# A graph and expert kernel: the one-hot matrices of the edge stage compared tile by tile with a number per lane

## The chip, the core and the metric

The kernel runs on one core of one Trainium2 chip, in one launch. The metric is the device time of that launch in microseconds (us). Five engines work beside each other on the core, each through its own list of instructions, in order: TensorE (PE in the profile, its weight loads PEld), VectorE (DVE), ScalarE (ACT), GpSimd (POOL) and SyncE (SP). They wait for each other by semaphores.

## The reference

A layer norm, a graph attention layer over 6,250 nodes and 106,250 edges (sorted by destination) with 8 heads of 32 columns, its own layer norm and ELU, a residual, then a second layer norm, a mixture of 8 experts (the best 2 for each node) and another residual:

```
hh = (x @ W).reshape(n, H, D)
s_src = einsum('nhd,hd->nh', hh, a_src);  s_dst = einsum('nhd,hd->nh', hh, a_dst)
scores = leaky_relu(s_src[src] + s_dst[dst], 0.2)
m = segment_max(scores, dst);  e = exp(scores - m[dst])
denom = segment_sum(e, dst);  alpha = e / denom[dst]
out = segment_sum(hh[src] * alpha[:, :, None], dst).reshape(n, H * D) + x
out = elu(layernorm(out) * gamma + beta)
...
for e in range(E):
    h = gelu(xf @ W1[e] + b1[e], approximate=False)
    out = out + w_dense[:, e:e + 1] * (h @ W2[e] + b2[e])
```

All of it is float32.

## The kernel before

Three stages follow each other, each with its own block of engine programs. `node_stage` normalises x, multiplies by W and writes a table of rows (256 columns of hh and 8 scores) to DRAM. `edge_stage` does the attention. `merged_stage` does the norms, the gating and the experts.

The change lies in `edge_stage`. The sorted edges are cut into 832 tiles of 128 edges, one edge to a lane (partition), and these into 52 batches (`NB`) of 16 tiles (`TB`). Two buffers (`b`) of a batch each hold the gathered rows `G` and the one-hot matrices `S`; both lie in one piece of SBUF that the profile calls `region`. For each tile:

- POOL gathers 128 rows of the table with one indirect DMA (L563). Before every second tile of batch i it waits on `acc_ready` until PE has done with the same two tiles of batch i-2, whose buffer it writes.
- DVE makes the tile's one-hot matrix S: lane e gets 128 numbers, 1.0 at the column of the edge's destination relative to the tile's first destination (`rel`), 0.0 elsewhere. `iota_f` holds the numbers 0 to 127 on every lane. This is step `TURN` of `front` (L680), once for four tiles: 128 x 512 elements. S has 129 columns; the last one (L679) marks the edges of the tile's last destination.
- PE turns S over (L784, as bfloat16), ACT copies it out of PSUM (L603), and PE multiplies the copy by destination scores (L794) into `psD`.
- At step `SCORE` DVE reduces those (L691), makes marks `kz` (L695), waits until all 16 gathers of the batch have landed and adds the source scores (L699), and scales (L704); PE turns `z` over (L798). Scans on DVE (L711, L720, L730, L732) find the segment maxima, ACT takes exp (L607), PE turns the weights over (L809, L811), ACT copies them (L612, L613), and DVE multiplies the gathered rows by them, four tiles at a time (`STRETCH`, L751).
- PE multiplies each tile by its S (L825, six passes: two halves of 128 rows and one of 8), DVE passes the partial sum of a segment from tile to tile (L761, L768), and ACT copies the tile's result out of one of four PSUM slots (L627).

What sets the order on an engine is a table, `PLACES`: each step has a place in tiles relative to the first tile of the batch that it serves, and `run` weaves these steps between the tiles of the batch in work:

```
"dve": {(TURN, 0): -28.5, (TURN, 1): -24.0, (TURN, 2): -22, (TURN, 3): -17, (SCORE, 0): -12, ...
...
"pe": {(TURN, 0): -27, (TURN, 1): -21, (TURN, 2): -16, (TURN, 3): -14, ...
```

The loop over batches is a loop on the chip (`eng.Fori`, two batches to a turn), so a column that depends on the batch is addressed through a register, which the engine's queue works out just ahead of the instruction.

Of the kernel before, what the change touches and what calls it, by code (L numbers as in the profile page):

```python
# [8 lines left out]
ALU = mybir.AluOpType  # L9
# [3 lines left out]
P = 128  # L13
# [11 lines left out]
TB = 16  # L25
# [26 lines left out]
class Link:  # L52
# [9 lines left out]
    def wait(self):  # L62
        self.eng.wait_ge(self.sem, self.base + self.n)
# [290 lines left out]
QT, QE = TB // 4, P // 4  # L354
# [43 lines left out]
def edge_stage(nc, table, sdst, srcT, dstT, dst_prev, firsts, lasts, acc, spare, slot_rows, blank_rows):  # L398
# [5 lines left out]
    with ExitStack() as ctx:  # L404
        def sb(name, shape, dt=F32):
            return ctx.enter_context(nc.sbuf_tensor(name, shape, dt))
# [4 lines left out]
        def sem(name):  # L411
            return ctx.enter_context(nc.semaphore(name))
# [6 lines left out]
        iota_f = sb("iota_f", [P, 5, P])  # L419
# [8 lines left out]
        rel = sb("rel", [P, ET])  # L428
# [12 lines left out]
        S = spare[:, 2 * TB * ROW:2 * TB * (ROW + C1)].rearrange("p (b t n) -> p b t n", b=2, t=TB)  # L441
# [39 lines left out]
        S_made = sem("S_made")  # L481
# [21 lines left out]
        def tiles(i):  # L503
            return bass.ds(i * TB, TB)
# [133 lines left out]
        def _(dve):  # L638
# [30 lines left out]
            def front(i, b, q, step, c):  # L669
# [2 lines left out]
                    link.base, link.n = SETUP + i * FRONT_LINKS, 0  # L672
                if step == TURN:

                    q = bass.ds(i * TB + c * QT, QT)

                    wait(dve, acc_ready, TB * (i - 2) + (c + 1) * QT)
                    if c == 3:
                        nc.vector.tensor_tensor(S[:, b, :, P], rel[:, tiles(i)], last_rel[:, tiles(i)], ALU.is_equal)  # L679
                    nc.vector.tensor_tensor(S[:, b, c * QT:(c + 1) * QT, 0:P], iota_f[:, 0:1, :].broadcast_to([P, QT, P]),  # L680
                                            rel[:, q][:, :, None].broadcast_to([P, QT, P]),
                                            ALU.is_equal).then_inc(S_made, 1)
                if c > 0 and step in (SCORE, LAST, CARRY, REFER):
                    link.wait()
                if step == SCORE:
# [59 lines left out]
                if step == STRETCH:  # L745
# [3 lines left out]
                    q = slice(c * QT, (c + 1) * QT)  # L749
# [14 lines left out]
            def tile(i, b, t):  # L764
# [3 lines left out]
                nc.vector.tensor_tensor(ends, ends, tmp[:, :, :], ALU.add).then_inc(carried, 1)  # L768

            run(dve, "dve", front, tile, lead)  # L770

        @block.tensor
# [951 lines left out]
```

## Time and profile before

| | |
|---|---|
| median of 3 runs | 2126.81 us (2125.89 to 2136.0) |
| the profiled execution, its own time | 2128.96 us |
| its span, first to last instruction | 2127.2 us |
| mean granted TensorE clock in it | 0.936 |
| busy share of the span | PE 89%, PEld 70%, DVE 61%, ACT 53%, POOL 52% |
| gathers of the edge stage | first at 100.09 us, last at 1178.78 us |
| end of the edge stage's multiplications, start of the next stage's | 1211.6 us, 1214.75 us |

The profile is that of one execution. "Busy" counts the time in which an engine executes something. Register operations, waits and the issue of a DMA by SP are not counted as busy; POOL's indirect DMAs are instructions of POOL and are counted. Duration and idle time of an instruction are given apart: where an instruction's record overlaps the next one's, the distance between two starts is less than the duration. A row of windows gives the stretch, its length, the busy time (and number of instructions) of PE, PEld, DVE, ACT and POOL in it, the granted TensorE clock, the busy share of the DMA engines and GB/s. A row of the timeline gives start, duration, engine, line, operation, what it writes and reads, and in brackets the idle time before it and what ended it; of a wait that had long been met, 0.30 us of POOL's idle time stays, as before a gather that waits for nothing.

### The profile page before, as it was taken

What the parts mean: (1) busy time and instruction counts of PE and PEld (TensorE: products, weight loads), DVE (VectorE), ACT (ScalarE), POOL (GpSimd) and SP (SyncE); (2) the same over time, 40 slices, a digit from 0 to 9 for tenths busy, and PEclk for the clock granted to TensorE, in tenths of its full rate; (3) what the DMA queues carried; (4) which work ended last, traced back from release to release, by engine and by line L of the source; (5) the groups of instructions that cost most, each with busy time, mean ns of one, the idle gap of its engine ahead of it and who ended that gap; (6) DMA issues with size and microseconds to landing.
All of it is one profiled execution on the core that took longest, in us unless ns stands there. A gap on an engine that the chain in (4) does not pass through costs nothing. (4 is left out here: it accounts for less than half of the span.)

```text
span 2127.2 us, 52763 instructions
## 1 busy us (share of the span) xinstructions
PE 1883.1 (89%) x13147; PEld 1497.8 (70%) x13147; DVE 1302.1 (61%) x5059; ACT 1136.5 (53%) x2408; POOL 1098.9 (52%) x1132
## 2 busy tenths in 40 slices
PE   6559989999899998999898735999999999999898
PEld 4436656666666665666666424999999999999897
DVE  5347768777777777777777575556555555433122
ACT  3336656566666666666665543555545455543232
POOL 1277777777777777777777111333332333332122
PEclk9869999999999999999999856999999999999999
DMA  5454444444444444444444256998988989888785
GB/s 165 132 118 116 110 114 113 113 115 112 111 114 111 114 114 110 115 114 110 113 114 108 73 183 161 210 209 209 209 192 200 209 199 212 204 195 189 171 179 110
DMA packets 347603, 312.21 MB, mean 147 GB/s; under 512 B 237001, under 2 KB 289929, under 8 KB 347197
## 3 DMA queue, kind: packets, MB, share of 16 engines
q1 hardware_dynamic: 280689, 164.69, 35.2%
q0 software_dynamic: 60144, 138.34, 25.6%
q10 hardware_dynamic: 6620, 7.48, 1.1%
q8 instruction: 58, 0.95, 0.2%
q14 instruction: 92, 0.75, 0.1%
HBM read 270.66 MB, written 41.67 MB: 147 GB/s over the span
## 5 line engine op out<-in xcount | busy, mean ns | idle before, releaser
L563 POOL DMA_INDIRECT region<-table,idx x832 | 811.8, 976 | 273.7 <-issue 223.3
L627 ACT COPY region<-psA 128x384 f32 x832 | 567.0, 682 | 373.7 <-DVE tmp L761 313.5
L825 PE MATMUL psA<-region 128*128 128x129 f32 x3328 | 609.6, 308 | 2.5 <-DVE region L751 2.1
L825 PEld LDWEIGHTS psA<-region 128*128 128x128 f32 x3328 | 462.7, 201 | 70.8 <-issue 31.0
L1076 POOL DMA_INDIRECT out<-ys,node x105 | 166.3, 1584 | 547.4 <-DVE ys L1495 503.9
L1609 PE MATMUL psH_x<-xsT,region 128*128 128x128 f32 x3360 | 400.5, 278 | 19.1 <-DMA region<-in_ffn_W 19.1
L1609 PEld LDWEIGHTS psH_x<-xsT,region 128*128 128x128 f32 x3360 | 391.0, 194 | 25.3 <-DMA region<-in_ffn_W 16.4
L1243 ACT ACTIVATE region<-psH_x,b1T 128x128 f32<-128x128 f32 x840 | 236.5, 372 | 288.8 <-PE psH_x L1609 288.3
L1622 PE MATMUL psY<-region 128*128 x1680 | 379.8, 379 | 0.0
L1622 PEld LDWEIGHTS psY<-region 128*128 128x128 f32 x1680 | 311.5, 190 | 37.7
L825 PE MATMUL psA<-region,Eb 128*8 128x129 f32 x1664 | 334.0, 284 | 0.0
L1491 DVE TENSOR_TENSOR yb<-psY,b2b 128x256 f32<-128x256 f32 x105 | 44.6, 425 | 392.5 <-PE psY L1622 392.5
L751 DVE TENSOR_TENSOR region<-region,psE 128x1024 f32<-128x1024 f32 x208 | 251.0, 1207 | 1.8
L768 DVE TENSOR_TENSOR psA<-psA,tmp 128x6 f32<-128x6 f32 x832 | 139.1, 167 | 104.4 <-PE psA L825 76.6
L825 PEld LDWEIGHTS psA<-region,Eb 128*8 128x8 f32 x1664 | 81.0, 87 | 107.4 <-issue 14.3
L761 DVE TENSOR_TENSOR tmp<-psA,XK 128x6 f32<-128x6 f32 x832 | 136.8, 164 | 22.1 <-DVE psA L768 0.3
L1064 POOL DMA_INDIRECT slot_rows<-xall,pos x98 | 100.0, 1021 | 92.5 <-DVE pos L1432 65.1
L680 DVE TENSOR_TENSOR region<-iota_f,rel 128x512 f32<-128x512 f32 x208 | 143.4, 690 | 5.7 <-issue 4.2
L603 ACT COPY ST<-psS 128x512 bf16<-128x512 bf16 x208 | 122.2, 587 | 40.3 <-PE psS L784 38.8
L784 PE MATMUL psS<-ident_b,region 128*128 128x128 bf16 x832 | 84.4, 225 | 31.8 <-DVE region L680 30.2
L784 PEld LDWEIGHTS psS<-ident_b,region 128*128 128x128 bf16 x832 | 48.2, 100 | 80.4 <-issue 41.5
L798 PE MATMUL psD<-ident_e,z 128*128 128x128 f32 x52 | 18.7, 359 | 81.5 <-DVE z L704 81.5
(215 smaller groups left out, 1633.8 us busy)
## 6 DMA issues: line engine op xcount, KB each, us to landing
region<-in_ffn_W SPq DMA_DIRECT2D x420, 256.0 KB
xs<-slot_rows SPq DMA_DIRECT2D x420, 32.0 KB
sdw<-sdst SPq DMA_DIRECT2D x832, 6.0 KB
region<-table,idx POOLq DMA_INDIRECT x832
region<-in_ffn_W SPq DMA_DIRECT2D x8, 1024.0 KB, 9.8
xr<-in_x SPq DMA_DIRECT2D x12, 512.0 KB, 5.5
out<-xr SPq DMA_DIRECT2D x12, 512.0 KB, 5.5
table<-row SPq DMA_DIRECT2D x5, 924.0 KB
```

The lines of the kernel that those rows point to most:

```text
L563: nc.gpsimd.indirect_dma_start(G[:, b, t, :], None, table, bass.IndirectOffsetOnAxis(idx[:, b, t:t + 1], 0)).then_inc(gathered[b], 16)
L627: nc.scalar.copy(acc[:, :, bass.ds(values[0][t % QT], P)], columns(t)[:, :, 0:P]).then_inc(acc_copied, 1)
L680: nc.vector.tensor_tensor(S[:, b, c * QT:(c + 1) * QT, 0:P], iota_f[:, 0:1, :].broadcast_to([P, QT, P]), rel[:, q][:, :, None].broadcast_t ...
L751: nc.vector.tensor_tensor(rows, rows, psE[:, c * QT * H:(c + 1) * QT * H].rearrange("p (t h) -> p t h", t=QT) [:, :, :, None].broadcast_to ...
L761: nc.vector.tensor_tensor(tmp[:, :, :], columns(t + SLOTS - 1)[:, :, P:P + 1].broadcast_to([P, 3, 2]), XK[:, b, t, :, :], ALU.mult).then_i ...
L768: nc.vector.tensor_tensor(ends, ends, tmp[:, :, :], ALU.add).then_inc(carried, 1)
L784: last = nc.tensor.transpose(psS[:, (t % QT) * P:(t % QT + 1) * P], S[:, b, t, 0:P].bitcast(BF16)[:, 1:2 * P:2], ident_b[:, :])
L825: last = nc.tensor.matmul(out, lhs, S[:, b, t, :], start=True, stop=True)
L1076: nc.gpsimd.indirect_dma_start(out, bass.IndirectOffsetOnAxis(node[:, i % 4, :], 0), ys[:, b, :], None, bounds_check=N - 1, oob_is_err=Fal ...
L1243: done = nc.scalar.activation(hT[:, b, m, :], psH[:, n, (m - n * MH) * P:(m - n * MH + 1) * P], ACT.Gelu, bias=b1T[:, bass.ds(e * KF + m, 1)])
L1609: done = nc.tensor.matmul(psH[:, n, (m - n * MH) * P:(m - n * MH + 1) * P], w1s[:, b, k, m * P:(m + 1) * P], turned[:, k, :, :], start=(k ...
L1622: done = nc.tensor.matmul(psY[:, b, 0:D], hT[:, b, m, :], w2[:, m, bass.ds(e * D, D)], start=(m == 0), stop=(m == KF - 1))
```

## The change

One compare over four tiles, whose two inputs are both tensors in SBUF (`iota_f` broadcast over the tiles, and `rel` broadcast along each tile's 128 columns), becomes four compares over a tile each. In these `iota_f` is the only tensor input, and the lane's number comes as a scalar operand of one column of `rel`. The semaphore is raised by the last of the four. The values are the same.

```diff
                 if step == TURN:
 
-                    q = bass.ds(i * TB + c * QT, QT)
-
                     wait(dve, acc_ready, TB * (i - 2) + (c + 1) * QT)
                     if c == 3:
                         nc.vector.tensor_tensor(S[:, b, :, P], rel[:, tiles(i)], last_rel[:, tiles(i)], ALU.is_equal)
-                    nc.vector.tensor_tensor(S[:, b, c * QT:(c + 1) * QT, 0:P], iota_f[:, 0:1, :].broadcast_to([P, QT, P]),
-                                            rel[:, q][:, :, None].broadcast_to([P, QT, P]),
-                                            ALU.is_equal).then_inc(S_made, 1)
+                    for t in range(QT):
+                        last = nc.vector.tensor_scalar(S[:, b, c * QT + t, 0:P], iota_f[:, 0, :],
+                                                       rel[:, bass.ds(i * TB + c * QT + t, 1)], None, ALU.is_equal)
+                    last.then_inc(S_made, 1)
```

On DVE this is the place inside the loop before the second quarter of a batch is made, ahead of L720 and L751. Before:

```order
L680 ISA
L680 TENSOR_TENSOR region<-iota_f,rel 128x4x128
L63 REGISTER_ALU
L720 ISA
L720 SCALAR_TENSOR_TENSOR Cb<-kc,Cb,psC 8x16
L751 TENSOR_TENSOR region<-region,psE 128x4x256
```

And with the change (lines after the edit are one lower):

```order
L679 ISA
L679 TENSOR_SCALAR region<-iota_f,rel 128x128
L679 ISA
L679 TENSOR_SCALAR region<-iota_f,rel 128x128
L679 ISA
L679 TENSOR_SCALAR region<-iota_f,rel 128x128
L679 ISA
L679 TENSOR_SCALAR region<-iota_f,rel 128x128
L63 REGISTER_ALU
L719 ISA
L719 SCALAR_TENSOR_TENSOR Cb<-kc,Cb,psC 8x16
L750 TENSOR_TENSOR region<-region,psE 128x4x256
```

Nothing else moves: each compare stands where its quarter stood, with a register row of its own ahead of it.

## Rows read from the trace of the kernel before

**Rows 1.** Windows: edge stage, its end, the rest; busy us of each engine, clock
```profile
100.00:1180.00 1080.00, 960.97 (x7111) 658.56 (x7112) 805.51 (x2947) 667.35 (x1166) 811.85 (x832) 0.93 0.47 113
1180.00:1215.00 35.00, 28.40 (x173) 18.62 (x172) 18.61 (x85) 19.78 (x32) 1.59 (x11) 0.95 0.07 10
1215.00:2127.00 912.00, 829.92 (x5560) 770.05 (x5559) 434.75 (x1860) 412.37 (x1096) 268.27 (x215) 0.94 0.83 192
```

**Rows 2.** Groups of instructions: the gather and the compare; busy, mean ns, idle before
```profile
L563 POOL DMA_INDIRECT region<-table,idx x832 | 811.8, 976 | 273.7 <-issue 223.3
L680 DVE TENSOR_TENSOR region<-iota_f,rel 128x512 f32<-128x512 f32 x208 | 143.4, 690 | 5.7 <-issue 4.2
```

**Rows 3.** Timeline of POOL: start, duration, idle before; pace, a pause, its first two gathers
```profile
100.09 1.40 POOL L563 DMA_INDIRECT region<-table,idx  x1 [5.96 <-DMA idx<-in_srcT]
101.80 3.48 POOL L563 DMA_INDIRECT region<-table,idx  x1 [0.31 <-issue]
...
390.84 0.95 POOL L563 DMA_INDIRECT region<-table,idx  x1 [0.30 <-issue]
394.15 0.94 POOL L563 DMA_INDIRECT region<-table,idx  x1 [2.36 <-issue]
...
1178.78 0.95 POOL L563 DMA_INDIRECT region<-table,idx  x1 [0.30 <-issue]
```

**Rows 4.** Who waited for whom, whole span: us in total, times, longest
```profile
DVE z L699 <- DMA region<-table,idx: 67.6, 36, 9.7
```

**Rows 5.** The gather's line: durations min/median/max in ns
```profile
L563 POOL DMA_INDIRECT region<-table,idx x832: 940/946/3484, 100.1 to 1178.8; - x167
```

**Rows 6.** Timeline of POOL: two stretched gathers, two that are not
```profile
335.88 1.31 POOL L563 DMA_INDIRECT region<-table,idx  x1 [0.30 <-issue]
...
452.44 1.43 POOL L563 DMA_INDIRECT region<-table,idx  x1 [0.30 <-issue]
...
1008.26 0.95 POOL L563 DMA_INDIRECT region<-table,idx  x1 [0.30 <-issue]
```

**Rows 7.** Timeline of DVE at those gathers
```profile
335.67 0.69 DVE L680 TENSOR_TENSOR region<-iota_f,rel 128x512 f32<-128x512 f32 x1
336.28 0.23 DVE L720 TENSOR_TENSOR_SCAN Cb<-kc,Cb,psC 8x16 f32<-8x16 f32 x1
...
452.36 0.68 DVE L680 TENSOR_TENSOR region<-iota_f,rel 128x512 f32<-128x512 f32 x1
...
1008.33 0.69 DVE L680 TENSOR_TENSOR region<-iota_f,rel 128x512 f32<-128x512 f32 x1
```

**Rows 8.** Timeline of DVE: compares and products with a number per lane, and what follows
```profile
94.22 0.42 DVE L647 TENSOR_SCALAR hx<-iota_f,head 128x384 f32<-128x384 f32 x1
94.56 0.23 DVE L648 TENSOR_SCALAR hsel<-iota_f,head 128x8 f32<-128x8 f32 x1
...
1591.09 0.35 DVE L1495 TENSOR_SCALAR ys<-yb,gate 128x256 f32<-128x256 f32 x1
1591.36 0.15 DVE L1478 COPY node<-side 128x1 int32<-128x1 int32 x1
```

**Rows 9.** Timeline of POOL at the last of these
```profile
1589.97 0.96 POOL L1064 DMA_INDIRECT slot_rows<-xall,pos  x1 [0.30 <-issue]
1591.24 1.04 POOL L1064 DMA_INDIRECT slot_rows<-xall,pos  x1 [0.30 <-issue]
```

**Rows 10.** One line of DVE: durations min/median/max in ns
```profile
L695 DVE TENSOR_SCALAR kz<-other x52: 209/216/221, 114.7 to 1180.0; 128x128 f32<-128x128 f32 x52
```

**Rows 11.** Timeline of DVE before two waits; the register row's cost
```profile
1013.10 0.68 DVE L680 TENSOR_TENSOR region<-iota_f,rel 128x512 f32<-128x512 f32 x1
...
1014.44 0.22 DVE L695 TENSOR_SCALAR kz<-other 128x128 f32<-128x128 f32 x1
...
1016.53 0.29 DVE L699 TENSOR_TENSOR z<-region,sd_e 128x128 f32<-128x128 f32 x1 [1.88 <-DMA region<-table,idx]
...
1025.03 0.16 DVE L761 TENSOR_TENSOR tmp<-psA,XK 128x6 f32<-128x6 f32 x1
1025.38 0.69 DVE L680 TENSOR_TENSOR region<-iota_f,rel 128x512 f32<-128x512 f32 x1 [0.19 <-issue]
```

**Rows 12.** Timeline of PE over the turn of a batch, wait for DVE, wait for z
```profile
1013.84 0.40 PE L784 MATMUL psS<-ident_b,region 128*128 128x128 bf16 x4 [0.48 <-DVE region L680]
...
1017.21 0.33 PE L798 MATMUL psD<-ident_e,z 128*128 128x128 f32 x1 [2.15 <-DVE z L704]
...
1018.52 1.23 PE L825 MATMUL psA<-region 128*128 128x129 f32 x4
...
1022.31 0.39 PE L825 MATMUL psA<-region,Eb 128*8 128x129 f32 x2
```

**Rows 13.** Windows of one batch each, from z to z: busy us, clock
```profile
332.60:351.70 19.10, 18.44 (x144) 12.52 (x142) 15.78 (x60) 13.58 (x25) 14.53 (x16) 1.00 0.48 114
...
455.80:475.90 20.10, 18.95 (x138) 13.18 (x138) 15.77 (x59) 12.73 (x23) 15.23 (x17) 0.92 0.49 118
475.90:496.60 20.70, 18.58 (x144) 12.52 (x142) 15.66 (x59) 13.61 (x25) 15.82 (x17) 1.00 0.46 111
```

**Rows 14.** Timeline of POOL: the last gather of a batch, the ninth of the next
```profile
1013.26 1.34 POOL L563 DMA_INDIRECT region<-table,idx  x1 [0.30 <-issue]
...
1024.96 0.95 POOL L563 DMA_INDIRECT region<-table,idx  x1 [0.30 <-issue]
```

## The prediction

> **What bounds the kernel now.** I read the windows first. The edge stage takes the 1080 us from 100 to 1180; PE is busy for 961 us of it, POOL for 812 and DVE for 806 [rows 1]. No engine is full by that count, and the most loaded, PE, need not be the bound. The stage after 1215 us has nothing of the change in it, so only the edge stage is asked about.
>
> The group of gathers has its idle time put down almost wholly to "issue", that is to nothing that the profile shows [rows 2]. The timeline of POOL tells why: a gather takes 0.95 us, 0.30 us pass, and the next begins, whether it had a wait or not; only once in 112 gathers is there a pause of 2.1 us more [rows 3]. POOL thus never waits for the rest of the kernel. The proof is the sum: 832 gathers by 1.25 us are 1040 us; 7 such pauses are 15; and the gathers' mean of 976 ns is 30 ns over their median of 946 [rows 2, 5], which over 832 is 25. Together 1080 us, against 1079 from the first gather's start to the last one's [rows 3]. In the other direction DVE waits for gathered rows before `z` in 36 of 52 batches [rows 4]. **POOL's gathers set the pace of the edge stage**, at 1079/52 = 20.7 us a batch, and PE, DVE and ACT follow.
>
> **What the change takes from POOL.** The 25 us of stretching are the only part that DVE can touch. Two gathers of 1.31 and 1.43 us [rows 6] stand beside compares that began 0.21 and 0.08 us before them [rows 7]: the stretched gather is longer by 0.36 and 0.48 us, which is the compare's start plus 0.56 us, less the gather's start (0.35, 0.48). A compare that begins 0.07 us after a gather's start stretches nothing [rows 6, 7]. So POOL needs something at its own start that the compare holds while its 512 elements stream, and does not need it later. Only operations of DVE with two tensors in SBUF show this; long ones with an operand in PSUM (L751) do not. Of the 25 us, the second gather of all has 2.5 [rows 3], and it is the one that the pause falls on; operations such as L689, L732 and L699 have some 2.5; 20 us are L680's. As a check: 208 compares, each catching a gather's start with a chance of 0.51/1.25, for 0.26 us on average, give 22 us.
>
> With the change no compare has two tensors in SBUF. What a short compare with a number per lane does is seen at a product of the same form: one of 256 elements that began 0.15 us before a gather made it 1.04 us long instead of 0.96 [rows 8, 9]. It still holds POOL up, but only while it streams, and it streams fast: after 384 elements the next operation starts 0.34 us later, after 256 elements 0.27 [rows 8], so 128 elements cost 0.07 us, and 0.13 to 0.14 us stay for each instruction. For the new compares that is 832 by 0.07/1.25 = 47 starts caught, for 0.035 us each: 1.6 us. Bounds of this price: nothing, if POOL slips in each time; and, if POOL is kept out over the whole burst of four, which is 0.68 us of hold in place of 0.51, 208 by 0.68/1.25 by 0.34 = 38 us. I take the lower, by the row of the product, which is the same kind of operation; the 38 stay for the range.
>
> **What it adds to DVE.** Start to start a new compare takes 0.07 + 0.13 = 0.20 us, four take 0.80, against 0.61 for one old compare (335.67 to 336.28) [rows 7, 8]. Each has a register row ahead of it; the queue works it out while the engine is busy. Four bursts a batch make 0.76 us, 40 us over the stage. Upper bound for one: 0.35 us, the distance from L761 to L680 where the old compare was held up by "issue" [rows 11]; then four cost 1.40, and a batch 3.2 us more.
>
> What covers it is the slack of everything behind POOL. A batch in which PE ran at full clock and did not wait long for z took 19.1 us [rows 13], against POOL's 20.7 now and 20.3 later; 1.2 us are to spare. Of DVE's four bursts two lie in PE's way, as far as I see: the one before L689, for which PE already waits 0.48 us [rows 12], and the one before L720 and L751, which delays the products of two tiles and with them ACT's copies. So PE's need grows by 0.4 us to some 19.5. The cover also costs less than it seems: PE's long wait for z (2.15 us) is followed by multiplications at 1.23 us in place of 0.71 [rows 12], and batches alternate between a granted clock of 1.00 and 0.92 [rows 13], that is, part of the stretch at 1.2 GHz instead of 2.4, which costs 1.3 to 1.4 us. With less waiting for z there is less of that. The other guard is POOL's own wait for the buffer: the ninth gather of a batch began at 1024.96, 2.3 us after PE's last pass over the tile whose buffer it waits for (to 1022.70) [rows 12, 14]. POOL would feel a lag of the others only beyond 2.3 us. If this cover were gone, each further microsecond a batch would cost 52.
>
> **The sum**, against the profiled execution's own 2128.96 us (1.8 over its span): less 20 of stretching, plus 1.6 of new stretching: 2110.5. The three runs' median is 2.2 below that execution, so **2109 us** in their terms, 0.8% less. The work after the last gather (1179.7 to 1211.6) holds no compare and stays. About 0.5% (11 us) is what a measurement of this kernel can tell from no change.
>
> **Rival 1: POOL is held up more, not less.** A rule of the Trainium skill's pages speaks against this change; first the row. L695, an operation of 128 elements with one tensor input, takes 216 ns, 209 to 221 over all 52 [rows 10], and the one at 1014.44 ran inside the gather of 1013.26, whose excess of 0.39 us the compare at 1013.10 accounts for alone (0.40 by the count above) [rows 11, 14]. So here neither DVE nor POOL waited for the other in the middle of an instruction. The Trainium skill, "SBUF — State Buffer", section "Who interferes with whom", says that VectorE in a mode that takes both ports and GpSimd exclude each other for a whole instruction, and that descriptors cannot be written meanwhile. By that rule the sum would be another. As a mechanism of this kernel: if each of the 832 compares stopped POOL for its 0.07 us wherever it falls in a gather, that is up to 58 us, and 58 - 20 = 38 us more in all; if POOL is kept out over bursts, 38 - 20 = 18 us more. It decides as soon as the new stretching passes 20 us. Price 2147, for the bounds' 18 to 38 us. For it: one stretched gather beside a product [rows 9]. Against it: L695.
>
> **Rival 2: DVE and PE become the bound.** The compare might not stream two elements at a time with an address from a register, or pay for its register row: 0.27 to 0.35 us for each. Then DVE has 1.9 to 3.2 us more a batch, the half of it on PE's way, and PE's need is 20.1 to 20.7 us, with a loss of clock in some batches of 1.4. POOL would wait for buffers, and a batch takes some 21.2 us against 20.7: 52 by 0.5 = 26 us more, 2153 at worst; halfway 2135. For it: PE's cover is only 1.2 us. Against it: L647, the same operation with the same inputs, streams fast [rows 8].
>
> **Rival 3: the gain is eaten by phases.** DVE's work is locked to POOL's through z, so L689 or the compares may come to lie on a gather's start in every batch: 52 by 0.13 us, and some waits for buffers. Time 2119, within 0.5%.
>
> **How the numbers follow.** My forecast has 0.66, rival 3 0.16, rival 1 0.09 and rival 2 0.09. The range, 2103 to 2134 us, takes in the forecast (all of the 25 us gone at the low end), rival 3 and the lower half of the two slow rivals. Faster by over 0.5%: 0.67. Within: 0.17. Slower: 0.16.
>
> **What would show it.** In the changed kernel's profile the gathers' mean falls from 976 ns to about 953, the first and last gather lie some 1061 us apart, and POOL still shows 0.30 us before each; DVE's group of compares has 832 entries of some 0.29 us, whose starts in a burst lie 0.20 us apart. Rival 1 shows as gathers of 1.0 us and more in number; rival 2 as idle time of POOL over 0.30 us put down to PE, and as fewer batches in which L699 waits for the gather. I would be wrong outright if the gathers got shorter and the stage did not.

## The result, and the profile after

| | before | changed |
|---|---|---|
| median | 2126.81 us | 2110.61 us (2108.62 to 2115.09, 6 runs) |
| ratio, with 95% interval | | 0.9923 (0.9905 to 0.9940) |
| span of the profiled execution | 2127.2 us | 2112.0 us |
| first gather to last gather | 1078.7 us | 1060.9 us |
| next stage's first multiplication | 1214.75 us | 1195.24 us |

The kernel became 16 us faster. The edge stage ends 19.5 us earlier in the profiled execution; of that 15 reach its end, since the last stage took 917 us in place of 912. A second profiled execution of the same changed kernel begins that stage at 1195.14 and spans 2106.2 us, 911 for the same stage, so the 4 us are scatter from one execution to the next and not the change. Of the 19.5 us, 17.8 lie between the first and the last gather, and 1.7 behind the last one: from its start to the next stage's are 34.3 us in place of 36.0.

The groups of the page that answer to [rows 2]:

```profile
L563 POOL DMA_INDIRECT region<-table,idx x832 | 793.2, 953 | 275.1 <-issue 238.1
L679 DVE TENSOR_SCALAR region<-iota_f,rel 128x128 f32<-128x128 f32 x832 | 186.2, 302 | 2.2
```

A gather takes 953 ns on average, 23 less than before: 19 us over 832. The new compares have 43 us more of DVE's busy time (186.2 against 143.4). POOL's idle time has not moved (275 against 274), so it still waits for nobody. The timeline of POOL, which answers to [rows 3]:

```profile
100.13 1.40 POOL L563 DMA_INDIRECT region<-table,idx  x1 [6.43 <-DMA idx<-in_srcT]
101.83 1.92 POOL L563 DMA_INDIRECT region<-table,idx  x1 [0.31 <-issue]
104.06 2.24 POOL L563 DMA_INDIRECT region<-table,idx  x1 [0.31 <-issue]
106.61 0.95 POOL L563 DMA_INDIRECT region<-table,idx  x1 [0.30 <-issue]
...
1000.67 1.02 POOL L563 DMA_INDIRECT region<-table,idx  x1 [0.30 <-issue]
...
1160.98 0.95 POOL L563 DMA_INDIRECT region<-table,idx  x1 [0.30 <-issue]
```

And DVE's timeline beside it (a row of "x4" or "x12" covers so many compares that follow each other at once):

```profile
101.33 2.30 DVE L679 TENSOR_SCALAR region<-iota_f,rel 128x128 f32<-128x128 f32 x12
103.56 0.17 DVE L677 TENSOR_TENSOR region<-rel,last_rel 128x16 f32<-128x16 f32 x1
103.64 1.64 DVE L679 TENSOR_SCALAR region<-iota_f,rel 128x128 f32<-128x128 f32 x8
105.20 0.27 DVE L688 TENSOR_TENSOR other<-dprev 128x128 f32<-128x128 int32 x1
...
1000.21 0.86 DVE L679 TENSOR_SCALAR region<-iota_f,rel 128x128 f32<-128x128 f32 x4
1000.99 0.15 DVE L760 TENSOR_TENSOR tmp<-psA,XK 128x6 f32<-128x6 f32 x1
```

Four compares take 0.78 us to the next operation's start (1000.21 to 1000.99), 0.195 each. The gather of 1000.67 began inside that burst and is 0.07 us longer than 0.95: one compare's hold, not the rest of the burst, which would have been 0.3. It stands for all: no gather in the loop whose start fell among compares is stretched by more than 0.10 us. The reader should also see what the sum did not hold: the second and third gather of the stage, beside 12 and 8 compares that stand back to back, are 0.97 and 1.29 us too long.

### The profile page after: what moved, and what is told of

It is laid out like the page before. It is cut to its first block and busy times, and to the rows that moved or that the text cites. A ratio compares the mean times of both kernels' runs of the same rounds, so it can differ in the third digit from the quotient of the medians.

```text
span 2112.0 us, 53963 instructions
## 1 busy us (share of the span) xinstructions
PE 1862.0 (88%) x13147; PEld 1482.7 (70%) x13147; DVE 1342.1 (64%) x5683; ACT 1134.3 (54%) x2408; POOL 1080.7 (51%) x1132
## 5 line engine op out<-in xcount | busy, mean ns | idle before, releaser
L563 POOL DMA_INDIRECT region<-table,idx x832 | 793.2, 953 | 275.1 <-issue 238.1
L824 PE MATMUL psA<-region 128*128 128x129 f32 x3328 | 590.0, 301 | 13.3 <-ACT region L627 6.3
L824 PEld LDWEIGHTS psA<-region 128*128 128x128 f32 x3328 | 445.9, 195 | 81.5 <-ACT region L627 42.1
L824 PE MATMUL psA<-region,Eb 128*8 128x129 f32 x1664 | 326.5, 278 | 0.0
L679 DVE TENSOR_SCALAR region<-iota_f,rel 128x128 f32<-128x128 f32 x832 | 186.2, 302 | 2.2
L793 PEld LDWEIGHTS psD<-sdw,ST 128*128 128x128 bf16 x832 | 34.8, 97 | 54.4 <-issue 35.2
```

The lines of the kernel that those rows point to most:

```text
L563: nc.gpsimd.indirect_dma_start(G[:, b, t, :], None, table, bass.IndirectOffsetOnAxis(idx[:, b, t:t + 1], 0)).then_inc(gathered[b], 16)
L679: last = nc.vector.tensor_scalar(S[:, b, c * QT + t, 0:P], iota_f[:, 0, :], rel[:, bass.ds(i * TB + c * QT + t, 1)], None, ALU.is_equal)
L824: last = nc.tensor.matmul(out, lhs, S[:, b, t, :], start=True, stop=True)
```

## The experiments

Two theories were set against each other. **A**: POOL's gathers are the bound of the edge stage, and a compare holds POOL up, at a gather's start alone, for as long as it streams with a second tensor in SBUF (or, with a number per lane, fast from SBUF). **B**: the gain is from something else in the new form, such as short instructions or DVE's timing. Beside them stood the question of how much more work DVE can take before PE and POOL wait for it. Ratios are to the kernel before, measured beside each. The burst is the median distance from the first of a quarter's compares to the next operation. A gather that nothing stretches takes 946 ns in some executions and 949 in others, so means of two executions can differ by 3 ns without a cause in the kernel.

| kernel | median us | ratio (95% interval) | gathers' mean ns | burst us |
|---|---|---|---|---|
| changed, again | 2111.51 | 0.9933 (0.9920 to 0.9947) | 953 | 0.79 |
| four tiles at once, from PSUM | 2104.87 | 0.9879 (0.9855 to 0.9903) | 950 | 0.61 |
| the same, again | 2101.96 | 0.9888 (0.9873 to 0.9904) | 946 | 0.61 |
| by tile, two tensors in SBUF | 2114.61 | 0.9929 (0.9907 to 0.9950) | 962 | 0.82 |
| by tile with a number per lane, from PSUM | 2107.79 | 0.9909 (0.9894 to 0.9924) | 952 | 1.04 |
| changed, start from PSUM | 2109.47 | 0.9922 (0.9908 to 0.9935) | 952 | 0.79 |
| one compare more in a burst | 2215.09 | 1.0414 (1.0394 to 1.0434) | 961 | 0.99 |
| the same, shifted | 2110.63 | 0.9926 (0.9910 to 0.9941) | 953 | 0.99 |
| two compares more | 2300.26 | 1.0792 (1.0768 to 1.0817) | 956 | 1.19 |
| every compare twice | 2297.34 | 1.0788 (1.0765 to 1.0812) | 964 | 1.61 |
| no register row | 2206.87 | 1.0385 (1.0367 to 1.0403) | 953 | 0.79 |

**Four tiles at once, with the numbers 0 to 127 in PSUM.** The kernel before with this edit:

```diff
+        iota_p = psE[:, 3 * P:4 * P]
...
+            nc.vector.tensor_copy(iota_p, iota_f[:, 0, :])
...
-                    nc.vector.tensor_tensor(S[:, b, c * QT:(c + 1) * QT, 0:P], iota_f[:, 0:1, :].broadcast_to([P, QT, P]),
+                    nc.vector.tensor_tensor(S[:, b, c * QT:(c + 1) * QT, 0:P], iota_p[:, None, :].broadcast_to([P, QT, P]),
```

> The kernel before, its compare still over four tiles at once, but with the row of numbers 0 to 127 read from a copy in PSUM, so that only one input tensor lies in SBUF. Theory A (a compare holds POOL only through its second tensor in SBUF, at a gather's start): L680's stretching of 20 us vanishes altogether, the gathers' mean falls from 976 to about 950 ns, DVE's burst stays at 0.61 to 0.65 us, the time is 2106 to 2109 us, a little below the changed kernel. Theory B (the gain came from making S in four short instructions, or from something in DVE's timing): mean 976 ns and about 2127 us, as before.

The page's groups, gathers and compares:

```profile
L564 POOL DMA_INDIRECT region<-table,idx x832 | 790.0, 950 | 274.3 <-issue 229.1
L682 DVE TENSOR_TENSOR region<-psE,rel 128x512 f32<-128x512 f32 x208 | 142.9, 688 | 5.3 <-issue 4.0
```

The compare is as long as before (688 against 690 ns) and as coarse, and the gathers' stretching is gone all the same, 976 to 950 ns, and with it more time than the change took. Only where one input lies differs between the two kernels, so what stretches the gathers is the compare's second tensor in SBUF, as A has it. How the change itself took the stretching away, by its operands or by its short instructions, is asked of the next kernel. The timeline of POOL also shows the stage's second gather free of its excess:

```profile
100.59 1.40 POOL L564 DMA_INDIRECT region<-table,idx  x1 [6.12 <-DMA idx<-in_srcT]
102.30 0.96 POOL L564 DMA_INDIRECT region<-table,idx  x1 [0.31 <-issue]
```

So the 2.5 us of the second gather in [rows 3], which the prediction laid to a pause, were the compares' as well. No pause falls there: the seven of the trace come before the 114th gather and each 112th after it.

**By tile, but with two tensors in SBUF.** The edit of the change, with `tensor_tensor` and the lane's number spread over 128 columns:

```diff
+                        last = nc.vector.tensor_tensor(S[:, b, c * QT + t, 0:P], iota_f[:, 0, :],
+                                                       rel[:, bass.ds(i * TB + c * QT + t, 1)].broadcast_to([P, P]), ALU.is_equal)
```

> Four compares over a tile each as in the change, but each still with two tensors in SBUF. Theory A with a hold for each instruction alone (POOL slips in between): 832 compares, each streaming for 0.133 us, catch 832 x 0.133/1.25 = 88 gathers for 0.067 us, 6 us in all; the mean is about 956 ns and the time about 2113 us. If POOL is kept out over a burst instead, its length of some 0.85 us stretches gathers by 30 us or more: mean over 976 ns, 2130 us or more. Theory B (short instructions alone give the gain): the same as the changed kernel, 953 ns and 2110 us.

The mean is 962 ns and the median of this execution 949. Of the 13 ns between them, 11 us in all, the second gather alone has 3.8 and the first 0.5; 6.6 are left, of which 5.6 fall on gathers whose start one of these compares covers, against the 6 that were expected. The second and third gather in POOL's timeline:

```profile
102.32 4.72 POOL L563 DMA_INDIRECT region<-table,idx  x1 [0.31 <-issue]
107.34 0.95 POOL L563 DMA_INDIRECT region<-table,idx  x1 [0.30 <-issue]
```

In the loop POOL does slip in between two short compares, and cutting the compare in four alone brings most of the gain there: the compare's 21 us of stretching in the loop became 6 with the cut, and 3 with the number per lane besides. B was thus wrong on what stretches a gather, but short instructions are the larger part of how the change helps. The median of 2114.6 lies 4 us over the changed kernel's, within the intervals, and the means tell the two apart: 962 against 953.

**The changed kernel with every compare made twice**, the second time into a spare tile (one more `tensor_scalar` ahead of each, into `extra[:, b, c * QT + t, :]`):

> The changed kernel with every compare made a second time into a spare tile: 1664 compares of 0.195 us, bursts of 1.56 us. Theory A: the hold on POOL only doubles, 6 us of stretching in place of 3, mean about 957 ns. Rival 1 of the prediction (a compare stops POOL wherever it falls in a gather): 1664 x 0.07 us x the 0.76 of the time in which a gather runs, 88 us, mean over 1040 ns. For the cover: DVE has 3.1 us more a batch, of which half lies on PE's way by my count, so that PE's need is 21 us against POOL's 20.4: POOL waits for buffers, and the time is about 2140 to 2150 us. If the cover is wider, 2113 us.

```profile
L564 POOL DMA_INDIRECT region<-table,idx x832 | 802.3, 964 | 448.2 <-PE psA L828 242.8
```

The 1664 compares stretch the gathers to 964 ns, far from the 1040 of rival 1. It is more than A's 957, and 6.2 of the 15 us are the stage's second and third gather, 4.27 and 3.82 us long. POOL's idle time rises from 275 to 448 us, and the profile puts it down to PE's passes over the tiles, whose buffers POOL wants: here the others are the bound. The price was well over the expected 2140 to 2150 us: a batch grew by 3.5 us for 3.1 us more of DVE, with the mean granted clock at 0.911 in place of 0.949.

**Two compares more in each four, and one more:**

> The changed kernel with two of each four compares made a second time into a spare tile: 1248 compares, bursts of 1.17 us, 1.56 us a batch more on DVE. Theory A: 4.5 us of stretching, mean about 955 ns; the cover behind POOL still holds (PE's need 20.3 against POOL's 20.4), 2112 to 2118 us. If DVE's work lies in PE's way in all four places: 2130 us or more, with POOL's idle time over 0.30 us put down to PE.

> The changed kernel with one of each four compares made a second time into a spare tile: bursts of 0.98 us, 0.78 us a batch more on DVE. The twice-made compares cost 3.1 us of DVE a batch and the batch got 3.3 us longer, so the cover is thinner than I predicted, and nearly all of DVE's work lies on the path: from some 19.2 us (a late batch of the changed kernel) to 20.0, and POOL at 20.4 still ahead but for the clock. Expected 2113 to 2122 us, with a few waits of POOL for PE. If the cover were as wide as predicted (half of the 0.78 on the path): 2111 us and no waits of POOL.

Both missed, and the first took as long as the double load, which no theory of DVE's work allows. The waits of the kernel with one more, and DVE's timeline at the end of a turn of the loop:

```profile
POOL region L564 <- PE psA L828: 137.4, 147, 3.1
...
DVE tmp L764 <- issue: 77.2, 23, 3.6
```

```profile
719.68 0.55 DVE L683 TENSOR_SCALAR region<-iota_f,rel 128x128 f32<-128x128 f32 x2
720.15 0.16 DVE L771 TENSOR_TENSOR psA<-psA,tmp 128x6 f32<-128x6 f32 x1
723.54 0.17 DVE L764 TENSOR_TENSOR tmp<-psA,XK 128x6 f32<-128x6 f32 x1 [3.23 <-issue]
```

DVE stands still for 3.2 us at the loop's turn, 23 times, and waits for nothing that the profile knows. The queue that brings instructions shows the rest; before and in the changed kernel it had 92 packets:

```profile
q14 instruction: 209, 1.70, 0.3%
```

**The same kernel, shifted** by 64 tiny fills ahead of the loop, which take 1.2 us once (5 were expected):

```diff
+            for n in range(64):
+                nc.vector.memset(shift_e[:, n:n + 1], 0.0)
```

> The kernel with one compare more in each burst took 2215 us, although the compares by tile from PSUM, which load DVE more, took 2108. In its trace DVE stands still for 3.2 us at each turn of the loop, waiting for nothing that the profile shows, and the queue that brings instructions moved 209 packets in place of 92. Here the same kernel has 64 tiny fills ahead of the loop, which move the loop's place in DVE's list of instructions and cost some 5 us once. If the stall comes from where the loop lies in the list, it goes or changes (packets near 92, 2115 to 2122 us without it). If it comes from the length of the loop or from the extra compares, it stays: 2215 us or a little more.

```profile
q14 instruction: 93, 0.76, 0.1%
```

The stall is gone, and 104 us with it: 2110.6 us. The loop itself is the same, so the stall came from where it lies in DVE's list of instructions; one shift was tried. One compare more in each burst thus costs nothing that can be measured, and the unshifted kernels with one and two more tell nothing of DVE's load.

**By tile, with a number per lane, from PSUM.** This loads DVE more than the change does, and by theory A its compares hold nobody:

```diff
+                        last = nc.vector.tensor_scalar(S[:, b, c * QT + t, 0:P], iota_p,
+                                                       rel[:, bass.ds(i * TB + c * QT + t, 1)], None, ALU.is_equal)
```

> Four compares with a number per lane as in the change, but the row of numbers is read from a copy in PSUM. No second tensor and no fast streaming: nothing holds POOL (mean 950 ns), but a compare streams 0.133 us and takes some 0.26 us start to start, 1.05 us a burst, 1.7 us a batch more of DVE than the kernel before. By the thin cover: 18.9 + 1.7 = 20.6 us and lost clock against POOL's 20.3, so POOL waits for buffers and the time is 2120 to 2150 us. If only half of DVE's work lies on the path: 2105 us, as the compare from PSUM over four tiles.

The burst as expected, in DVE's timeline:

```profile
717.19 1.13 DVE L681 TENSOR_SCALAR region<-psE,rel 128x128 f32<-128x128 f32 x4
718.24 0.23 DVE L721 TENSOR_TENSOR_SCAN Cb<-kc,Cb,psC 8x16 f32<-8x16 f32 x1
```

But the thin cover, which I had come to believe in after the kernels with more compares, did not show: 2107.8 us, POOL's idle time 274 us. What is left of the cover shows in who waits for gathered rows. The waits of DVE's step z on the gathers, of this kernel and of the changed one; before it was 67.6 us, 36 times [rows 4]:

```profile
DVE z L700 <- DMA region<-table,idx: 13.4, 8, 6.9
```

```profile
DVE z L698 <- DMA region<-table,idx: 47.4, 38, 9.1
```

At 1.05 us a burst z seldom has to wait for a gather: DVE nearly keeps POOL's pace. I read that as a cover almost used up, which still holds.

**The changed kernel and the first PSUM kernel side by side:**

> The changed kernel itself, beside the others of this call: 2110 us, gathers' mean 953 ns.

> The compare over four tiles from PSUM again, on the same chip as the changed kernel: 4 to 6 us under it, of which 5 us are stretching that the changed kernel still has (2.3 us of it at the stage's start), 2105 us.

2111.5 against 2102.0 us, ratios 0.9933 and 0.9888 whose intervals do not meet: the older coarse compare, fed from PSUM, beats the change. With mean and median at 946 ns its gathers behind the first are stretched by nothing any more. The difference was expected at 4 to 6 us; it is 6.0 between the two profiled executions and 9.5 between the medians, and the other 3.5 have no account here.

**Where POOL gets in.** In the changed kernel's loop each compare has a register row ahead of it; at the stage's start none has. Two kernels ask about that. In the first a quarter's four numbers are copied one step ahead, so that the scalars lie at a fixed place:

```diff
+                    nc.vector.tensor_copy(relq[:, (c + 1) % 2, :],
+                                          rel[:, bass.ds(i * TB + (c + 1) * QT, QT)]).then_inc(rel_made, 1)
...
+                                                       relq[:, c % 2, t:t + 1], None, ALU.is_equal)
```

> In the changed kernel's loop each compare has a register row ahead of it and POOL slips in between two compares; at the stage's start, where the addresses are constants and 12 and 8 compares stand back to back, its second and third gather were stretched by 0.97 and 1.29 us, far over one compare's hold. Here a quarter's four numbers are copied into a fixed place one step ahead (one copy of 128 x 4 a quarter), so that the four compares of the loop have no register row between them. If POOL gets in only through the gap that the row leaves: bursts of 0.73 us, a start in them held to the burst's end, some 30 us of stretching in place of 3, mean 985 ns, about 2135 us. If the gap has nothing to do with it: mean 953 ns and 2110 to 2113 us.

The gathers' mean is 953 ns and the burst 0.79 us, as with the rows: the row neither costs time nor lets POOL in. Its 2207 us are laid to the stall at the loop's turn (208 packets of instructions, 83 us of idle time of DVE put to "issue"); no shifted version of it was run. In the second the compares of the first two batches read from PSUM:

> The changed kernel, but the compares of the first two batches, which stand back to back at the stage's start, read the row of numbers from a copy in PSUM. If those compares are what stretched the second and third gather (by 0.97 and 1.29 us), both take 0.95 us now, the stage's last gather begins 2.3 us earlier, and the time is 2108 us. If it is the first use of something: unchanged, 2110 us.

Its second gather, in POOL's timeline:

```profile
99.75 1.40 POOL L564 DMA_INDIRECT region<-table,idx  x1 [5.87 <-DMA idx<-in_srcT]
101.46 0.96 POOL L564 DMA_INDIRECT region<-table,idx  x1 [0.31 <-issue]
```

So the compares at the start did it. Its first gather lies at 99.8 and its last at 1158.3, 2.3 us less apart than the changed kernel's; the median, 2109.5 against 2110.6 us, lies within the interval. Why POOL is kept out through several compares there, and only by one of four in the loop, stays open. It is not that they stand back to back with constant addresses. The shifted kernel with one compare more has them so as well, but they begin after its second gather has begun; its timelines of POOL and of DVE:

```profile
101.83 0.97 POOL L565 DMA_INDIRECT region<-table,idx  x1 [0.31 <-issue]
103.10 0.95 POOL L565 DMA_INDIRECT region<-table,idx  x1 [0.31 <-issue]
104.35 1.02 POOL L565 DMA_INDIRECT region<-table,idx  x1 [0.30 <-issue]
105.68 0.96 POOL L565 DMA_INDIRECT region<-table,idx  x1 [0.30 <-issue]
```

```profile
102.50 0.34 DVE L684 TENSOR_SCALAR extra<-iota_f,rel 128x128 f32<-128x128 f32 x1
102.70 0.87 DVE L686 TENSOR_SCALAR region<-iota_f,rel 128x128 f32<-128x128 f32 x4
...
106.71 0.88 DVE L686 TENSOR_SCALAR region<-iota_f,rel 128x128 f32<-128x128 f32 x4
```

Three of these four gathers start among the compares, and the longest is 1.02 us.

## Why the prediction was right, and where not

- **POOL's gathers set the pace.** Right. The forecast for first to last gather was some 1061 us, measured 1060.9, and every kernel without the stall and with up to 1.05 us a burst followed the gathers' mean.
- **The hold at a gather's start.** Right, and shown by the compare from PSUM. Of its size one part was wrongly put: 20 us were L680's in the loop (20.7 by gathers whose start it covers), but the 2.5 us of the second gather, laid to a pause, were L680's too. That this did not show in the total was luck: the changed kernel has 2.3 us at the same place, which the sum did not have either. The prediction credits the gain to the compare's form; the kernel by tile with two tensors shows that the cut in four did most of it.
- **The new stretching**, predicted 1.6 us. The mean's 7 ns over the median are 5.8 us: 0.5 at the first gather as before, 2.3 at the next two, some 3 in the loop. The term was too small. In the loop 61 starts were stretched by a compare, by 0.05 us on average and 0.10 at most, in place of 47 by 0.035; and the start of the stage was overlooked.
- **What it adds to DVE.** Right: 0.20 us a compare predicted, 0.195 measured, and 0.18 us a burst more than the old compare, 37 us over the stage against the predicted 40.
- **Neither waits in the middle of an instruction.** This step, read from L695 alone, holds for POOL and not for DVE. A compare takes 282 ns at the median, but up to 524. One of the longest, and the gather beside it:

```profile
346.53 0.52 DVE L679 TENSOR_SCALAR region<-iota_f,rel 128x128 f32<-128x128 f32 x1
```

```profile
346.06 0.94 POOL L563 DMA_INDIRECT region<-table,idx  x1 [0.30 <-issue]
```

It ends at 347.05, and the gather at 347.00. All 103 compares of the stage over 0.35 us end so, 0.05 to 0.12 us behind a gather's end; those that begin in a gather's first 0.45 us take no longer than elsewhere. So a compare that is still running in the last fifth of a gather, from some 0.75 us on, is done only when the gather is. From PSUM none took more than 0.353 us (median 343), nor with two tensors by tile more than 0.361. It costs little: the next compare mostly begins on time.
- **The cover.** That it holds was right, for what the change adds and for another 0.8 to 1.0 us a batch on DVE (one compare more shifted, and the tile from PSUM). Beyond that the estimate failed: with the count of half of DVE's work on PE's way, the kernel with every compare twice was put at 2140 to 2150 us, and took 2297. How DVE's work divides between PE's way and beside it, and how much of this price is lost clock, was not measured.
- **Rival 1** is refuted: 1664 compares gave 964 ns, where a stop wherever they fall asked for over 1040. The Trainium skill, "SBUF — State Buffer", section "Who interferes with whom", has the two engines exclude each other for a whole instruction. By that, a gather of 0.95 us would have kept compares waiting for up to its length; the trace has a wait of up to 0.24 us, at a gather's end alone, and the measurement decides. The same section has an operation with two SBUF inputs contend with a GpSimd instruction that reads SBUF, and one with at most one such input, outside the modes that take both ports, with none; the compare over four tiles from SBUF and from PSUM, 976 against 950 ns, agrees. **Rival 2** did not come; without the stall, POOL's waits for PE appear only with the compares made twice. **Rival 3** is at most the 3 us of the loop.
- **The number.** 2109 us predicted (its own terms add up to 2108.4), 2110.6 measured. It came so near with help: the two parts at the second and third gather cancel, and the work behind the last gather, which was said to stay, took 1.7 us less. That work takes 34.3 to 36.9 us in the kernels at POOL's pace, the changed one with its start from PSUM 36.4, so the 1.7 are hardly the change's; what sets them is open.

## What to carry to other kernels

An engine at 52% busy can be the bound: look whether its instructions follow each other at a fixed distance and wait for nobody. If it is, look for what lengthens its instructions: here another engine's compares did by 3%, which no busy share shows and a group's mean above its median does. Moving one operand to PSUM removed it more cheaply than a new instruction did. When an experiment adds instructions to a loop, look at the instruction queue's packets before its time is believed.

## What the runs showed that I had not expected

- The place of the loop in DVE's list of instructions can cost 3 to 5.5 us at each turn (23 stalls of up to 3.6 us, 45 of up to 5.5 with two compares more), over 90 us in all; 64 one-element fills ahead of the loop removed it. The packets of the instruction queue tell: 208 or 209 with the stall, 92 or 93 without. It is not the loop's length: with every compare twice the loop is the longest, and has 93. What of the place decides was not tried.
- The compares at the stage's start held one gather for 3.8 us (twenty with two tensors, 4.72 us long), while in the loop four of them let POOL in after one. Where they began only after the second gather, they too let POOL in after one.
- The two engines keep each other out at opposite ends of a gather: the compare keeps POOL from starting one, and a compare with a number per lane from SBUF that runs into the last fifth of a gather is done only at its end.
